# Expert part of an attention and mixture-of-experts kernel: where GpSimd gathers the rows of the next block

**Trace summary.** The page is one execution under the profiler, slowest core; times in us unless marked ns, Lnnn a source line. Parts: engine busy times, 40 slices in busy tenths (PEclk is TensorE's granted clock), DMA queues, the critical chain, the costliest instruction groups (busy, mean ns, idle before and its releaser), DMA issues.

```text
span 2128.9 us, 51399 instructions
## 1 busy us (share of the span) xinstructions
PE 2014.9 (95%) x16208; PEld 1954.9 (92%) x16209; DVE 1483.7 (70%) x4388; ACT 1230.4 (58%) x2775; POOL 1256.6 (59%) x1336
## 2 busy tenths in 40 slices
PE   6999999999269999999999999999999999999997
PEld 6988888888269999999999999999999999999997
DVE  3777877877547767667667767677676677666666
ACT  3566666666335656555656556556566565655654
POOL 1367667667746556565555565466565555655655
PEclk9999999999679999999999999999999999999999
DMA  5244344442222112111211211131131212221221
GB/s 184 85 129 146 122 126 133 135 129 91 81 97 87 41 43 90 50 51 40 89 54 47 96 56 52 46 102 55 53 104 60 66 56 69 64 62 62 74 70 57
DMA packets 102433, 173.10 MB, mean 81 GB/s; under 512 B 26499, under 2 KB 70622, under 8 KB 102256
## 3 DMA queue, kind: packets, MB, share of 16 engines
q0 software_dynamic: 45584, 84.59, 13.1%
q1 hardware_dynamic: 56800, 88.00, 12.7%
HBM read 121.41 MB, written 69.21 MB: 90 GB/s over the span
## 4 chain that ended last, share of the span: by engine, by line
PE 58%; issue 6%; POOL 3%; DVE 2%; DMA 1%; DVEq 1%; POOLq 0%
PE y_ps L1359 29%; PE h_ps L1343 27%; PE tb_ps L1324 2%; POOL rows L1075 1%; DMA out<-y,put_idx 1%; POOL base L1088 1%; POOL rstd_b L1081 1%; DVE h_lo L1268 1%; POOL out L1096 1%; DMA rows<-x_rows,pick_idx 0%; DVE y_raw L1215 0%; DVE y L1248 0%; DVE w_hi L1285 0%; DVEq L1023 0%; DVEq L1024 0%
## 5 line engine op out<-in xcount | busy, mean ns | idle before, releaser
L1169 ACT ACTIVATE h_ps<-h_ps,b_sb 128x256 f32<-128x256 f32 x1032 | 415.7, 445 | 594.8 <-PE h_ps L1343 594.7
L1359 PE MATMUL y_ps<-w_hi,h_hi 128*128 128x256 f32 x2064 | 590.4, 286 | 9.2 <-DVE h_lo L1268 8.8
L1343 PE MATMUL h_ps<-bt_hi,w_hi 128*128 128x256 f32 x2064 | 573.6, 278 | 3.5 <-issue 2.1
L1359 PE MATMUL y_ps<-w_hi,h_lo 128*128 128x256 f32 x2064 | 576.3, 279 | 0.0
L1359 PE MATMUL y_ps<-w_lo,h_hi 128*128 128x256 f32 x2064 | 575.8, 279 | 0.0
L1343 PE MATMUL h_ps<-bt_lo,w_hi 128*128 128x256 f32 x2064 | 572.2, 277 | 0.0
L1343 PE MATMUL h_ps<-bt_hi,w_lo 128*128 128x256 f32 x2064 | 572.1, 277 | 0.0
L1359 PEld LDWEIGHTS y_ps<-w_hi,h_hi 128*128 128x128 f32 x2064 | 390.5, 189 | 15.5 <-DVE h_lo L1268 15.2
L1343 PEld LDWEIGHTS h_ps<-bt_hi,w_hi 128*128 128x128 f32 x2064 | 389.3, 189 | 5.3 <-issue 3.5
L1268 DVE TENSOR_TENSOR h_lo<-h_ps,h_hi 128x512 fp32r<-128x512 f32 x516 | 344.4, 682 | 66.4 <-ACT h_hi L1172 66.2
L1359 PEld LDWEIGHTS y_ps<-w_hi,h_lo 128*128 128x128 f32 x2064 | 389.7, 189 | 0.0
(11 more groups left out here) (211 smaller groups left out, 3405.5 us busy)
## 6 DMA issues: line engine op xcount, KB each, us to landing
xt_raw<-in_x_t SPq DMA_DIRECT2D x32, 512.0 KB
x_raw<-in_x SPq DMA_DIRECT2D x64, 256.0 KB, 3.7
w_raw<-in_w SPq DMA_DIRECT2D x16, 1024.0 KB
x_rows<-x_sb SPq DMA_DIRECT2D x32, 512.0 KB, 3.5
out<-alone SPq DMA_DIRECT2D x32, 512.0 KB, 4.4
rows<-x_rows,pick_idx POOLq DMA_INDIRECT x260
out<-y,put_idx POOLq DMA_INDIRECT x260, 2.5
base<-out,base_idx POOLq DMA_INDIRECT x258
```

What stands on the lines that cost most here:

```text
L1169: nc.scalar.activation(half, half, ACT.Gelu_apprx_tanh, bias=b1_sb[:, bass.ds(e * FT + 2 * g + i, 1)]).then_inc(gelu_done, 1)
L1343: ins = nc.tensor.matmul(h_ps[:, g, (f % 2) * BLK:(f % 2 + 1) * BLK], w[:, c:c + P], v[:, k, :], start=(i == 0), stop=(i == 3 * DK - 1))
L1359: ins = nc.tensor.matmul(y_ps[:, t, :], v[:, g, h:h + P], w[:, c:c + D], start=(f == 0 and t == 0 and part == 0), stop=(f == FT - 1 and t ...
```

**Starting point.**

| what | value |
|---|---|
| time, median of 3 | 2131.46 us |
| profiled execution: its own time | 2130.67 us |
| profiled execution: span | 2128.9 us |
| busy PE | 2014.9 us, 95% |
| busy PEld (weight loads) | 1954.9 us, 92% |
| busy DVE (VectorE) | 1483.7 us, 70% |
| busy ACT (ScalarE) | 1230.4 us, 58% |
| busy POOL (GpSimd) | 1256.6 us, 59% |
| granted TensorE clock, mean | 0.979 |
| chain that ended last, by engine | PE 58%, issue 6%, POOL 3%, DVE 2%, DMA 1% |

**Reference program.**

```python
x = _layernorm(x + attention(x, Wq, Wk, Wv, Wo, bo))
logits = x @ wr.T                          # T x 8
vals, idx = top_k(logits, 2)               # gating = softmax over the two
keep = mask & (pos < cap)                  # pos: place of the token in its expert's queue
xg = x_pad[dispatch]                       # rows of each expert, gathered
h = gelu(einsum('ecd,edf->ecf', xg, w1) + b1)
y = einsum('ecf,efd->ecd', h, w2) + b2
out = segment_sum(y * g, dispatch)         # summed by token
x = _layernorm(x + out)
```

**Patch.** The gather for block n still waits until ScalarE has taken the former rows out of the buffer (`next_done`) and VectorE has written the indices (`pick_ready`); it now also waits for `y_raw_done` to reach n. The call for the next block stands in the body of block n with the argument n + 1, so what it waits for is the sum of the block before, which VectorE makes at the end of its own body n - 1. Nothing else differs.

```diff
                 def gather(n):
+
                     pool.wait_ge(next_done, n)
-                    wait_apart(pool, pick_ready, n + 1)
+                    pool.wait_ge(pick_ready, n + 1)
+                    wait_apart(pool, y_raw_done, n)
                     for t in range(BT):
                         pool.indirect_dma_start(
                             out=rows[:, t, :], out_offset=None, in_=x1_dram,
```

**Effect.** Run time went up by 1.4%.

The changed kernel takes 2161.86 us (median of 6, 2159.18 to 2163.82) against 2131.8 us: ratio 1.0141, 95% interval 1.0127 to 1.0155. It is 30 us slower, inside the 2%.

What follows compares the result with a forecast made beforehand. TensorE was taken to bound the expert part; 97 x 0.25 us = 24 us plus a few us for turns with weight splits gave 2131 + 26 = 2157 us, 8 times in 10 within 2132 to 2175.

Steps and rivals of the forecast that it cites:

- 24 us for the steady blocks: Expert part: 97 of 129 blocks each lose 0.25 us on TensorE through the late power, 24 us in all.
- the gathered rows would still land in time: Second gather, issued near 1211.6, lands near 1214.1, before the transposes just ahead of 1215.49; no cost.
- GpSimd's timing: Gather starts 0.86 us after its release; gathers end at 1212.4 to 1212.8, power comes 0.6 to 1.0 us late.
- VectorE's slack: Second h_lo ends near 1214.87, its weight load starts at 1215.49; 0.62 us swallows most of the delay, leaving 0 to 0.35.
- The first four turns of an expert: 32 of 129 blocks, where the sum comes earlier against GpSimd's work or VectorE is held anyway; left out of the 97.
- The fourth, with its weight splits: Turns with weight splits were to add a few us to the total.
- this idle time: GpSimd's 2.75 us of waiting in a steady block, between gather and power, moves ahead of the gather; no work added.

**Why the prediction was partly right and partly wrong.**

The time (2157 us forecast, 2161.86 us measured) was near, but more than half of the loss came from a place where the prediction had said that none would come. That the sum came out so near is luck: it had 24 us for the steady blocks, which lost 9.7 us, and nothing for the collision, which cost 17.4 us.

**The main cause: the gather lost its lead over the load of the next weights.** The prediction said that the gathered rows would still land in time, by the 2.5 us that a put (GpSimd's write of finished rows) takes to land. That step failed in six blocks, one for each load of 2 MB of weights that falls between the blocks. There the second half of the gather landed 5.8 to 6.0 us after its issue (median of all gathers 2.8 us), the transposes of TensorE waited 1.8 to 2.1 us, and the six blocks took 17.4 of the 30 us. With the weights asked for 3.7 us later, and the change kept, the kernel took 2147.69 us and these blocks lost 0.9 us; much the same delay (4.0 to 4.2 us) in the kernel before gave 2129.11 us, no difference. All blocks had been sized as one steady block. A row of a block without the load does not tell how long a gather takes beside it.

The gather had run into the same load before the change, and had landed as late: 6.3 us after its issue in a block where TensorE's matmuls waited 0.2 us for it. But there it was issued 6.2 to 6.8 us ahead of the transposes in these six blocks. Now it starts behind the sum (VectorE's sum of the second product and the bias, which the change makes it wait for), 3.8 to 4.0 us ahead of the time at which TensorE is ready for it. VectorE makes that sum right after the last split of the former weights, and the load waits for just that split. The two are locked together in every expert that has such a load.

In three of the six blocks the clock made it worse. The changed kernel's chain in one of them (expert 2), and the stretches of another (expert 5; us, busy us of PE, PEld, DVE, ACT, POOL, granted clock, DMA share, GB/s):

```profile
1022.56 5.80 DMA rows<-x_rows,pick_idx
...
1028.41 0.65 PE tb_ps L1326 x4
1029.06 5.77 PE y_ps L1361 x36
```
```profile
1604.00:1606.50 2.50, 1.09 (x8) 1.09 (x9) 0.69 (x2) 0.40 (x1) 2.02 (x2) 0.93 0.59 197
1606.50:1609.00 2.50, 2.50 (x14) 2.50 (x13) 1.00 (x4) 0.72 (x2) 0.00 (x0) 0.50 0.15 52
1609.00:1612.00 3.00, 3.00 (x26) 3.00 (x26) 0.07 (x1) 0.00 (x0) 0.00 (x0) 0.91 0.00 0
```

After TensorE had stood still for the rows, the granted clock fell to 0.50, the 1.2 GHz of its two levels, and came back to 2.4 GHz in the next stretch (0.91 over it). The rest of the second product took 5.77 us in the block of expert 2, against 4.10 us in that of expert 3, where the clock stayed at 1.00. The three blocks with a fall lost 3.5 to 3.7 us, the three without 1.8 to 2.4 us. TensorE had waited about as long in both kinds (1.9 to 2.1 us and 1.8 to 2.1 us); what decided between them is not shown.

**GpSimd's timing: right.** The start of a gather behind a wait was put at 0.86 us and measured 0.85 us. The power (GpSimd's step that raises the variances to minus one half, behind the gather) was to come 0.6 to 1.0 us late and came 0.69 us late.

**The steady blocks: a loss came, but a smaller one and by another way.** The prediction let 0.25 us of the power's delay reach TensorE as a wait in each of 97 blocks, 24 us. In 87 blocks from the sixth of an expert on it was 0.11 us each, 9.7 us, and no wait. VectorE's slack, put at 0.62 us, was about right: of the power's 0.69 us, 0.58 us came through to the low part (the part of the split product that VectorE makes and TensorE needs next), and over the whole kernel TensorE's matmuls wait 8.3 us for low parts, where it was 8.8 us before. What is lost is the pace of the matmuls. Two steady blocks of the changed kernel in the chain:

```profile
1246.99 5.44 PE h_ps L1345 x48
...
1254.28 4.27 PE y_ps L1361 x36
1258.55 5.65 PE h_ps L1345 x48
```

The same 48 matmuls take 5.44 us in one block and 5.65 us in the next, with nothing waiting, at the full clock. With the power delayed by 0.71 us in the kernel before, the gather left ahead of it and no tile moved, the steady blocks grew by the same amount (0.107 us). So the slower pace comes with the delay of the power and of what stands behind it on GpSimd, and does not need the gather behind the sum. Why the pace differs is not settled.

**The first four turns of an expert (its first four blocks): mostly right.** They were said to be held by other work: the second and third lose 0.7 us together over all experts. The fourth, with its weight splits, loses 1.0 us, where a few were forecast. What was missed is the fifth, the first behind the splits, into which the load falls.

**Two blocks more.** GpSimd pauses for about 2 us once in some 215 us, in both kernels. Timeline of before, then of the changed kernel:

```profile
1470.60 0.97 POOL L1075 DMA_INDIRECT rows<-x_rows,pick_idx  x1 [2.19 <-issue]
```
```profile
1489.67 1.03 POOL L1077 DMA_INDIRECT rows<-x_rows,pick_idx  x1 [3.31 <-issue]
1492.85 0.97 POOL L1077 DMA_INDIRECT rows<-x_rows,pick_idx  x1 [2.15 <-issue]
...
1493.84 0.74 POOL L1083 TENSOR_TENSOR rstd_b<-rstd_b,minus_half_b 128x2 f32<-128x2 f32 x1
```

Before, such a pause between the two gathers of a block ended in the 2.75 us of idle time ahead of the power, and its block took the usual 11.50 us. The change has taken that idle time from there, and the pause now delays the power: two blocks lose 1.9 us each, 3.8 us together. The prediction had counted this idle time as moved and had not asked what else it had absorbed.

Together: 17.4 us of collisions, 9.7 us of steady blocks, 3.8 us of pauses, 1.0 us of the fourth turns and 0.7 us of the second and third. The first blocks of the experts took 2.9 us less, and the expert part began 1.9 us later, which the change does not explain; all of it makes the 31.7 us between the two profiled executions. The first blocks took 2.5 us less with the weights put off as well, and 0.9 us less without the change; why is open.

**What to carry to other kernels.**

When a transfer gets a new release, look for other transfers that the same event, or one right beside it, releases: a gather whose lead just covered a bulk load may from then on always come too late behind it. Check landing times in the blocks that hold the bulk load, not in the steady one. Idle time of an engine off the critical path is also what absorbs its rare pauses; moving it behind or ahead of a dependency changes which pauses count.

**What the runs showed of the hardware that was not expected.**

A gather whose landing was 2.8 us in the median took 5.8 to 6.3 us beside a load of 2 MB on another queue, in both kernels.

An unused tile of 8 bytes a partition, which moved the tiles allocated behind it, cost 35 us (2165.39 us against 2130.64 us): 48 matmuls took 5.76 us instead of 5.44 us without any wait. Which of the moved operands does it was not tried. A tile of 128 values in the same place, in the control with the later weights, cost nothing (2129.11 us). A scrap tile in an experiment is therefore to be put where it moves nothing. And the same matmuls go at two paces in the changed kernel, 5.44 and 5.65 us for 48, from block to block at the same granted clock.
